# Value scratch and v_diag ordered by head, with one transfer for two groups, in a gated cross-attention and feed-forward kernel

## The chip, the core and the metric

The kernel runs on one core of a Trainium2 chip. The metric is the device time of one execution in microseconds (us). Five engines work side by side: TensorE (PE, with its weight loads shown apart as PEld), VectorE (DVE), ScalarE (ACT), GpSimd (POOL) and SyncE (SP). In this kernel SP computes nothing: it issues nearly all transfers between HBM and SBUF, one after the other, in the order of its program.

## The reference

A block with 16 sequences of 512 rows and 512 columns: cross-attention with 16 heads of 32 columns over 77 context rows each, and a feed-forward part behind it, each added to the input through a tanh gate.

```python
def _L0_xattn_ref(x1, x2, Wq, bq, Wk, bk, Wv, bv, Wo, bo):
    q = x1 @ Wq.T + bq
    k = x2 @ Wk.T + bk
    v = x2 @ Wv.T + bv
    ...
    scores = jnp.einsum('bhnd,bhmd->bhnm', q, k) * scale
    attn = jax.nn.softmax(scores, axis=-1)
    o = jnp.einsum('bhnm,bhmd->bhnd', attn, v)
    o = o.transpose(0, 2, 1, 3).reshape(b, n, DIM)
    return o @ Wo.T + bo
...
x = x + jnp.tanh(g_xattn[0]) * _L0_xattn_ref(_layernorm(x, axis=-1), ctx_1024, ...)
x = x + jnp.tanh(g_ffn[0]) * _L0_ffn_ref(_layernorm(x, axis=-1), ...)
```

## The kernel before

Every matrix product runs as three passes (`matmul3`, L56): each fp32 operand is split into a high and a low part, called parts 0 and 1 below, and high by high, high by low and low by high are added up.

The program has three stages. `setup` transposes the weights and computes keys and values of all 16 batches in four rounds of four batches. Keys and values of a round go out to scratch tensors in HBM (`k_parts`, `v_parts`). `attention` handles one batch per turn, and `ffn` runs last over all batches again.

The 16 heads form four groups (g = 0 to 3) of four heads. For the product of probabilities and values, the four heads of a group are laid on a block diagonal, `v_diag`, of 4 x 77 = 308 rows in three pieces of 128 partitions, so that one set of nine matmuls (`value_product`) gives 128 columns of the output for 512 rows. Groups 0 and 2 start at row 0 of their block diagonal, groups 1 and 3 at row 52, since a pair of groups shares the transposed probabilities. A head that lies across a border of 128 rows needs two transfers, so a group needs six (`pieces`), and a batch 24. Each of the six brings one head's rows, both parts, in runs of 32 numbers (128 bytes).

A turn of attention has four slots, each with the scores of one group of this batch and with the value product of the group two slots earlier: slot 0 and slot 1 finish groups 2 and 3 of the batch before, slots 2 and 3 finish groups 0 and 1 of this one. Turns 2 to 13 are a loop over pairs of turns; the other turns are written out. In SP's program a slot is: reload a tile of the residual (L793), load the next batch's keys for this group (L254, four transfers), at slot 2 load `x_in` (L790), store a finished tile (L801, which waits for VectorE's gated output, L1062), then wait for the slot's value product and load the group's values for the next batch (`load_values`, L260). A group's values are thus loaded right after its last use, a whole turn ahead of the next one. GpSimd adds the output bias to each reloaded residual tile (L855) between its normalisations of probabilities (L844). For batch 0 GpSimd issues the 24 value loads itself, in `setup`.

In `setup`, ScalarE writes the high part of the values into `v_pair` (L518, `values_hi`), VectorE the low part (L594, `values_lo`), and SP stores `v_pair` to `v_parts` (L352).

Of the kernel before, what the change touches and what calls it, by code (L numbers as in the profile page):

```python
# [30 lines left out]
F32 = mybir.dt.float32  # L31
# [5 lines left out]
P = 128  # L37
# [45 lines left out]
def gated_attention_ffn_kernel(nc, x, ctx_in, g_xattn, g_ffn, wq, bq, wk, bk, wv, bv, wo, bo,  # L83
# [27 lines left out]

    x1 = nc.dram_tensor("x1_scratch", [B, N, D], F32).ap()
    k_parts = nc.dram_tensor("k_scratch", [B, G, P, 2, M], F32).ap()
    v_parts = nc.dram_tensor("v_scratch", [B * M, 2, D], F32).ap()

    ctx_rows = ctx_in.rearrange("b m d -> (b m) d")
    x_tiles = x.rearrange("b (t p) d -> b p t d", p=P)
# [4 lines left out]
    with ExitStack() as whole:  # L122
# [104 lines left out]
        woT = [sb(att, f"woT{i}", [P, KT, D], F32R) for i in range(2)]  # L227
        qT = [[sb(att, f"qT{s}_{i}", [P, N], F32R) for i in range(2)] for s in range(2)]
        k_diag = sb(att, "k_diag", [P, G, 2, GC], F32R)
        v_diag = sb(att, "v_diag", [P, G, 2, NC, P], F32R)  # L230
        cleared = sem(whole, "cleared")
        keys_loaded = [sem(whole, f"keys_loaded{g}") for g in range(G)]
        values_loaded = [sem(whole, f"values_loaded{g}") for g in range(G)]

        first_keys_loaded = sem(whole, "first_keys_loaded")
        first_values_loaded = sem(whole, "first_values_loaded")
# [17 lines left out]
                queue.dma_start(k_diag[rows, g, :, j * M:(j + 1) * M].bitcast(F32), k_parts[b, g, rows])\  # L254
                  .then_inc(loaded, 16)

        def load_values(queue, b, g, loaded):
            for j, c, p0, m0, n in pieces[g % 2]:
                cols = slice(g * P + j * DH, g * P + (j + 1) * DH)
                queue.dma_start(v_diag[p0:p0 + n, g, :, c, j * DH:(j + 1) * DH].bitcast(F32),  # L260
                                v_parts[bass.ds(M * b + m0, n), :, cols]).then_inc(loaded, 16)

        def setup():
            with ExitStack() as st:  # L264
# [7 lines left out]
                ctxT = [sb(st, f"ctxT{i}", [P, KT, ROWS], F32R) for i in range(2)]  # L272
                kT = sb(st, "kT", [P, G, CB, 2, M], F32R)
                v_sum = [sb(st, f"v_sum{j}", [P, D]) for j in range(RT)]
                v_pair = [sb(st, f"v_pair{j}", [P, 2, D], F32R) for j in range(RT)]
                work = [sb(st, f"phase_work{i}", [P, FT]) for i in range(4)]

                wk_loaded = [sem(st, f"wk_loaded{kt}") for kt in range(KT)]
# [53 lines left out]
                @block.sync  # L332
                def _(sp):
                    def load_weight(i, w):
                        sp.dma_start(w_raw[i][:, :, :], w.rearrange("(t p) k -> p t k", p=P))\
                          .then_inc(weights_loaded[i], 16)

                    def load_context(r):
                        for j in range(RT):
                            sp.dma_start(ctx_raw[0:v_rows(j), j, :], ctx_rows[bass.ds(ROWS * r + P * j, v_rows(j))])\  # L340
                              .then_inc(ctx_loaded, 16)

                    def store_keys(r):
                        for g in range(G):
                            sp.wait_ge(proj_split, G * r + g + 1)
                            sp.dma_start(k_parts[bass.ds(CB * r, CB), g].rearrange("b p t m -> p b t m"),
                                         kT[:, g, :, :, :].bitcast(F32)).then_inc(k_stored[g], 16)

                    def store_values(r):
                        for j in range(RT):  # L350
                            sp.wait_ge(v_split, RT * r + j + 1)
                            sp.dma_start(v_parts[bass.ds(ROWS * r + P * j, v_rows(j))],  # L352
                                         v_pair[j][0:v_rows(j), :, :].bitcast(F32)).then_inc(v_stored[j], 16)

                    for kt in range(KT):
                        sp.dma_start(w_raw[0][:, :, kt * P:(kt + 1) * P],
                                     wk.rearrange("(t p) k -> p t k", p=P)[:, :, kt * P:(kt + 1) * P])\
                          .then_inc(wk_loaded[kt], 16)
                    load_context(0)
                    load_weight(1, wv)  # L360
                    sp.dma_start(x_in[:, :, :], x_tiles[0]).then_inc(x_loaded, 16)
                    load_weight(2, wq)
                    sp.dma_start(bv_rows[:, :], bv.rearrange("(a d) -> a d", a=1).to_broadcast([P, D]))\
                      .then_inc(bv_loaded, 16)
                    load_weight(3, wo)
                    sp.wait_ge(t_full, CTX0_AT + KT)
                    load_context(1)
                    store_keys(0)
                    store_values(0)
                    with sp.Fori(1, ROUNDS - 1) as r:  # L370

                        sp.wait_ge(t_full, ctx_at(r) + KT)
                        load_context(r + 1)
                        store_keys(r)
                        store_values(r)
                    store_keys(ROUNDS - 1)
                    sp.wait_ge(t_full, X_AT + KT)
                    sp.dma_start(x_in[:, :, :], x_tiles[1]).then_inc(x_loaded, 16)
                    store_values(ROUNDS - 1)
                    for stored in k_stored + v_stored:  # L380
                        sp.wait_ge(stored, 16 * ROUNDS)

                @block.gpsimd
                def _(pool):
# [4 lines left out]
                                       base=0, pattern=[[-1, P]], channel_multiplier=1).then_inc(ident_ready, 1)  # L389

                    pool.memset(k_diag[:, :, :, :].bitcast(F32), 0.0)
                    pool.memset(v_diag[:, :, :, :, :].bitcast(F32), 0.0).then_inc(cleared, 1)
                    rstd_of(pool, 1)

                    pool.wait_ge(cleared, 1)
# [2 lines left out]
                        load_keys(pool, 0, g, first_keys_loaded)  # L398
                    for j in range(RT):
                        pool.wait_ge(v_stored[j], 16)  # L400
                    for g in range(G):
                        load_values(pool, 0, g, first_values_loaded)

                @block.tensor
                def _(pe):
# [88 lines left out]
                def _(act):  # L494
# [18 lines left out]
                    def values_hi(r, j):  # L513
                        act.wait_ge(v_summed, RT * r + j + 1)
                        if not (isinstance(r, int) and r == 0):
                            act.wait_ge(v_stored[j], 16 * r)
                        n = v_rows(j)
                        act.activation(v_pair[j][0:n, 0, :], v_sum[j][0:n, :], ACT.Copy).then_inc(v_hi, 1)  # L518

                    row = 0  # L520
                    for vec in (b1, phases, w_real, w_imag, bq, bk):
# [42 lines left out]
                def _(dve):  # L564
# [26 lines left out]
                    def values_lo(r, j):  # L591
                        n = v_rows(j)
                        dve.wait_ge(v_hi, RT * r + j + 1)
                        dve.tensor_tensor(v_pair[j][0:n, 1, :], v_sum[j][0:n, :], v_pair[j][0:n, 0, :].bitcast(F32),  # L594
                                          ALU.subtract).then_inc(v_split, 1)

                    steps = [0]
# [82 lines left out]
        def attention(st):  # L680
# [107 lines left out]
            def _(sp):  # L788
# [14 lines left out]
                def turn(b, parity, place):  # L803
                    for g, s in enumerate(slots_of(b, place)):
# [14 lines left out]
                                load_x(x_tiles[b + 2])  # L819
                        if s.output:  # L820
                            store_y(s.output[0], s.output[1], s.output[2])
                        if s.finish and place != AFTER and not (place == LAST and g >= 2):
                            sp.wait_ge(m_full, s.values[0])
                            load_values(sp, s.back[0] + 1, s.back[1], values_loaded[s.back[1]])

                sp.dma_start(bo_rows[:, :], bo.rearrange("(a d) -> a d", a=1).to_broadcast([P, D])).then_inc(bo_loaded, 16)
                for tile in range(NT):
# [49 lines left out]
            def _(pe):  # L877
# [46 lines left out]
                def value_product(b, g, n, bank, probs_split):  # L924
                    pe.wait_ge(t_split, probs_split)
                    if isinstance(b, int) and b == 0:
                        pe.wait_ge(first_values_loaded, 16 * PIECES * G)
                    else:
                        pe.wait_ge(values_loaded[g], 16 * PIECES * b)
                    pe.wait_ge(m_split, n - 2)  # L930
                    for c in range(NC):
                        mm = matmul3(pe, m_bank[bank][:, :], lambda p: v_diag[:, g, p, c, :],
                                     lambda p: probsT[p][:, g % 2 * (NC - 1) + c, :], c == 0, c == NC - 1)
                    mm.then_inc(m_full, 1)

# [494 lines left out]
```

## Time and profile before

| | |
|---|---|
| time, median of 3 runs | 2258.82 us (2257.52 to 2259.79) |
| span of the profiled execution, first to last instruction | 2257.7 us |
| TensorE busy | 2212.9 us, 98% of the span |
| VectorE, ScalarE, GpSimd busy | 1412.5, 1210.5, 407.9 us |
| granted TensorE clock, mean | 0.995 |
| packets under 512 bytes, of all | 66128 of 136690 |

The profile page gives no time of the profiled execution beside its span; the median of the runs stands 1.1 us above that span. Setup lasts to about 99.7 us of the span, attention to about 825.7 us, and the feed-forward stage takes the rest. Engines named with a q (SPq, PEq) are their sequencers; a transfer on SPq is the time that its issue took.

### The profile page before, as it was taken

How to read it: one execution, taken by the hardware profiler on the slowest of the kernel's cores; microseconds unless marked ns; L12 is line 12 of the kernel's file. 1: busy time of each engine (PE TensorE's matmuls, PEld its weight loads, DVE VectorE, ACT ScalarE, POOL GpSimd, SP SyncE). 2: the span in 40 equal slices, each digit the busy share in tenths (PEclk: the TensorE clock that was granted, in tenths of full speed). 3: DMA queues.
4: the chain of work that ended last, by engine and by line, in shares of the span. 5: the costliest groups of instructions: out<-in, count | busy, mean ns of one | idle time of the engine just before them, and what ended most of it. 6: DMA issues, size and time to landing. Idle time of an engine off the chain costs nothing.

```text
span 2257.7 us, 33637 instructions
## 1 busy us (share of the span) xinstructions
PE 2212.9 (98%) x10625; PEld 1850.6 (82%) x10625; DVE 1412.5 (63%) x2536; ACT 1210.5 (54%) x3571; POOL 407.9 (18%) x341
## 2 busy tenths in 40 slices
PE   8989999999999989999999999999999999999999
PEld 6778888888888877888888888888888888888887
DVE  5566776676677648656656556566565565665654
ACT  3477777776777746444444444444444444444443
POOL 5133333333333311101101011011011010110110
PEclk9999999999999999999999999999999999999999
DMA  7513222322322232101101101101011011011010
GB/s 228 178 33 99 80 84 77 103 80 79 93 86 81 83 134 86 55 19 38 56 19 37 56 19 37 56 0 56 19 37 56 19 37 56 19 37 53 3 38 19
DMA packets 136690, 137.92 MB, mean 61 GB/s; under 512 B 66128, under 2 KB 80988, under 8 KB 136586
## 3 DMA queue, kind: packets, MB, share of 16 engines
q1 hardware_dynamic: 134810, 136.16, 18.8%
q0 software_dynamic: 1344, 0.64, 0.2%
q14 instruction: 77, 0.63, 0.1%
q8 instruction: 27, 0.44, 0.1%
q10 hardware_dynamic: 432, 0.04, 0.0%
HBM read 93.13 MB, written 43.65 MB: 61 GB/s over the span
## 4 chain that ended last, share of the span: by engine, by line
PE 62%; DVE 1%; ACT 1%; issue 0%; ACTq 0%
PE m_bank L56 30%; PE pair_bank L56 30%; PE t_bank L1230 1%; DVE w_split L1332 0%; DVE hidden L1359 0%; ACT relu L1292 0%; DVE turns L1355 0%; ACT hidden L1301 0%; ACT turns L1303 0%; DVE stats L170 0%; DVE relu L1342 0%; DVE sine L1352 0%; ACT L1308 0%; ACT sine L1308 0%; ACT w_split L1288 0%
## 5 line engine op out<-in xcount | busy, mean ns | idle before, releaser
L56 PE MATMUL m_bank<-xT,w_split 128*128 128x512 f32 x3072 | 743.6, 391 | 4.0 <-DVE w_split L1332 4.0
L56 PE MATMUL pair_bank<-w_split,relu 128*128 128x512 f32 x3072 | 738.5, 389 | 2.0 <-DVE relu L1342 1.9
L56 PEld LDWEIGHTS pair_bank<-w_split,relu 128*128 128x128 f32 x3072 | 576.1, 188 | 123.6 <-issue 2.3
L56 PEld LDWEIGHTS m_bank<-xT,w_split 128*128 128x128 f32 x3072 | 576.3, 188 | 123.1 <-DVE w_split L1332 4.4
L1308 ACT ACTIVATE sine<-turns 128x512 f32<-128x512 f32 x256 | 161.8, 632 | 383.6 <-DVE turns L1355 383.6
L1292 ACT ACTIVATE relu<-hidden 128x512 fp32r<-128x512 f32 x256 | 161.9, 632 | 371.3 <-PE m_bank L56 286.2
L995 ACT ACTIVATE exps<-pair_bank,exp_bias 128x77 f32<-128x77 f32 x1024 | 318.7, 365 | 70.0 <-DVE exp_bias L1041 69.8
L1342 DVE SCALAR_TENSOR_TENSOR relu<-hidden,relu 128x512 fp32r<-128x512 f32 x256 | 180.9, 707 | 265.8 <-ACT relu L1292 265.8
L1359 DVE SCALAR_TENSOR_TENSOR hidden<-sine,sine_gain,hidden 128x512 f32<-128x512 f32 x256 | 197.1, 770 | 170.0 <-ACT sine L1308 170.0
L190 POOL TENSOR_TENSOR rstd<-var_eps,minus_half 128x4 f32<-128x4 f32 x32 | 38.2, 1195 | 1220.0 <-DVE var_eps L186 1220.0
L995 ACT ACTIVATION_READ_ACCUMULATOR exps<-pair_bank,exp_bias 128x1 f32 x1024 | 252.9, 247 | 0.0
L844 POOL TENSOR_TENSOR probs<-exps,exp_inv 128x616 f32<-128x616 f32 x128 | 155.9, 1218 | 351.5 <-DVE exp_inv L1046 351.5
L1355 DVE TENSOR_TENSOR turns<-turns,sine 128x512 f32<-128x512 f32 x256 | 191.8, 749 | 8.8
L56 PE MATMUL m_bank<-xT,wqT 128*128 128x512 f32 x768 | 190.6, 397 | 0.0
L56 PE MATMUL m_bank<-woT,oT 128*128 128x512 f32 x768 | 186.0, 392 | 0.0
L1352 DVE TENSOR_SCALAR sine<-turns 128x512 f32<-128x512 f32 x256 | 121.9, 476 | 97.4 <-ACT turns L1303 97.4
L1301 ACT ACTIVATE hidden<-m_bank,columns 128x512 f32<-128x512 f32 x256 | 171.9, 671 | 4.9 <-PE m_bank L56 4.9
L1303 ACT ACTIVATE turns<-m_bank,turns_phase 128x512 f32<-128x512 f32 x256 | 173.6, 678 | 0.0
L56 PEld LDWEIGHTS m_bank<-woT,oT 128*128 128x128 f32 x768 | 144.1, 188 | 31.1
L56 PEld LDWEIGHTS m_bank<-xT,wqT 128*128 128x128 f32 x768 | 142.0, 190 | 27.2
L56 PE MATMUL m_bank<-probsT,v_diag 128*128 128x512 f32 x576 | 146.2, 398 | 3.1 <-DVE probsT L1031 3.1
L56 PE MATMUL pair_bank<-k_diag,qT 128*128 128x308 f32 x768 | 127.6, 316 | 5.1 <-PEq L264 3.0
(118 smaller groups left out, 1953.6 us busy)
## 6 DMA issues: line engine op xcount, KB each, us to landing
x_in<-in_x_dram SPq DMA_DIRECT2D x16, 1024.0 KB, 5.3
residual<-in_x_dram SPq DMA_DIRECT2D x64, 256.0 KB, 2.6
x_scratch<-residual SPq DMA_DIRECT2D x64, 256.0 KB, 2.0
x_in<-x_scratch SPq DMA_DIRECT2D x16, 1024.0 KB, 5.6
residual<-x_scratch SPq DMA_DIRECT2D x64, 256.0 KB, 3.3
out_dram<-residual SPq DMA_DIRECT2D x64, 256.0 KB, 2.1
w_chunk<-in_L_ffn_W_dram SPq DMA_DIRECT2D x16, 512.0 KB, 3.6
k_scratch<-kT SPq DMA_DIRECT2D x16, 308.0 KB, 4.7
```

The costliest lines, as they stand in the source:

```text
L56: mm = pe.matmul(out, stationary(s), moving(m), start=first and n == 0, stop=last and n == len(PASSES) - 1)
L190: pool.tensor_tensor(rstd[:, :], var_eps[:, :], minus_half[:, :], ALU.pow).then_inc(rstd_ready, 1)
L844: pool.tensor_tensor(probs[g // 2][:, HALF * half:HALF * (half + 1), g % 2 * GC:(g % 2 + 1) * GC] .rearrange("p n (h m) -> p n h m", m=M), ...
L995: e = act.activation(exps[half][:, n, h * M:(h + 1) * M], pair_bank[half][:, n, h * M:(h + 1) * M], ACT.Exp, bias=exp_bias[half][:, i:i + ...
L1292: act.activation(relu[f % 2][0][:, :], hidden[f % 2][:, :], ACT.Relu).then_inc(relu_hi, 1)
L1301: act.activation(hidden[f % 2][:, :], m_bank[f % 2][:, :], ACT.Identity, bias=b1_col[:, f % FT:f % FT + 1])
L1303: act.activation(turns[:, :], m_bank[f % 2][:, :], ACT.Identity, scale=0.1 / TWO_PI, bias=turns_phase[:, f % FT:f % FT + 1]).then_inc(h_re ...
L1308: act.activation(sine[:, :], turns[:, :], ACT.Sin, scale=TWO_PI_BELOW).then_inc(sine_ready, 1)
L1342: dve.scalar_tensor_tensor(out=relu[f % 2][1][:, :], in0=hidden[f % 2][:, :], scalar=0.0, in1=relu[f % 2][0][:, :].bitcast(F32), op0=ALU.m ...
L1352: dve.tensor_scalar(sine[:, :], turns[:, :], ROUND_MAGIC, ROUND_MAGIC, ALU.add, ALU.subtract)\
L1355: dve.tensor_tensor(turns[:, :], turns[:, :], sine[:, :], ALU.subtract).then_inc(part_ready, 1)
L1359: dve.scalar_tensor_tensor(out=hidden[f % 2][:, :], in0=sine[:, :], scalar=sine_gain[:, f % FT:f % FT + 1], in1=hidden[f % 2][:, :], op0=A ...
```

## The change

The scratch tensor of the values gets the order row, head of the pair, group of the pair and part, column, where a pair is groups 0 and 2 or groups 1 and 3. The eight head places hold the four heads of the first pair, then the four of the second. One head's rows of both groups of a pair and of both parts are then one run of 512 bytes per row in HBM, and one transfer brings them. `v_diag` is indexed by g % 2 and g // 2. `load_values` takes the pair (`second`) instead of the group, issues six transfers for it, and is called only at slots 0 and 1, for the batch of this turn, where before it was called at all four slots. With the six pieces of a pair that is 12 transfers a batch, 24 before, as the order of instructions shows too. ScalarE and VectorE write `v_pair` in runs of 32 numbers instead of one run of 512.

```diff
-    v_parts = nc.dram_tensor("v_scratch", [B * M, 2, D], F32).ap()
+    v_parts = nc.dram_tensor("v_scratch", [B * M, 2 * HG, 2 * G // 2, DH], F32).ap()
...
-        v_diag = sb(att, "v_diag", [P, G, 2, NC, P], F32R)
+        v_diag = sb(att, "v_diag", [P, 2, G // 2, 2, NC, P], F32R)
...
-        def load_values(queue, b, g, loaded):
-            for j, c, p0, m0, n in pieces[g % 2]:
-                cols = slice(g * P + j * DH, g * P + (j + 1) * DH)
-                queue.dma_start(v_diag[p0:p0 + n, g, :, c, j * DH:(j + 1) * DH].bitcast(F32),
-                                v_parts[bass.ds(M * b + m0, n), :, cols]).then_inc(loaded, 16)
+        def load_values(queue, b, second, loaded):
+
+            for j, c, p0, m0, n in pieces[second]:
+                queue.dma_start(v_diag[p0:p0 + n, second, :, :, c, j * DH:(j + 1) * DH]
+                                .rearrange("p g s d -> p (g s) d").bitcast(F32),
+                                v_parts[bass.ds(M * b + m0, n), HG * second + j]).then_inc(loaded, 16)
+
+        def by_head(row):
+
+            return row.rearrange("p (g h d) -> p g h d", g=G // 2, d=DH)
+
+        def part(pair, s):
+
+            return pair.rearrange("p h (g s) d -> p g h s d", s=2)[:, :, :, s, :]
...
-                    for g in range(G):
-                        load_values(pool, 0, g, first_values_loaded)
+                    for second in range(2):
+                        load_values(pool, 0, second, first_values_loaded)
...
-                        act.activation(v_pair[j][0:n, 0, :], v_sum[j][0:n, :], ACT.Copy).then_inc(v_hi, 1)
+                        act.activation(part(v_pair[j][0:n, :, :, :], 0), by_head(v_sum[j][0:n, :]), ACT.Copy)\
+                           .then_inc(v_hi, 1)
...
-                        if s.finish and place != AFTER and not (place == LAST and g >= 2):
+                        if s.finish and place != AFTER and g < 2:
                             sp.wait_ge(m_full, s.values[0])
-                            load_values(sp, s.back[0] + 1, s.back[1], values_loaded[s.back[1]])
+                            load_values(sp, b, g, values_loaded[g])
...
-                        pe.wait_ge(values_loaded[g], 16 * PIECES * b)
+                        pe.wait_ge(values_loaded[g % 2], 16 * PIECES * b)
```

SP in the loop over turns, slot 2 from the load of `x_in` on, before: the store of the tile, then the wait for the value product and the first of six value transfers (ISA and REGISTER_ALU rows are waits and address arithmetic).

```order
L790 DMA x_in<-in_x_dram 128x4x512
L801 ISA [waits m_split_a]
L801 DMA x_scratch<-residual 128x512
L823 REGISTER_ALU
L260 ISA [waits m_full_a]
L260 DMA v_diag<-v_scratch 77x2x32
```

The same place after the change: slot 3's reload of the residual follows the store at once.

```order
L801 DMA x_in<-in_x_dram 128x4x512
L812 ISA [waits m_split_a]
L812 DMA x_scratch<-residual 128x512
L807 REGISTER_ALU
L804 ISA [waits x1_stored0]
L804 DMA residual<-in_x_dram 128x512
```

Six value transfers are gone from slot 2, and six from slot 3 in the same way. SP at the end of slot 0, before:

```order
L801 DMA x_scratch<-residual 128x512
L823 REGISTER_ALU
L260 ISA [waits m_full_a]
L260 DMA v_diag<-v_scratch 77x2x32
L260 ISA
L260 DMA v_diag<-v_scratch 51x2x32
```

And after, where the place in the program and the waits are the same, and each transfer is twice as wide:

```order
L812 DMA x_scratch<-residual 128x512
L834 REGISTER_ALU
L260 ISA [waits m_full_a]
L260 DMA v_diag<-v_scratch 77x4x32
L260 ISA
L260 DMA v_diag<-v_scratch 51x4x32
```

What moved is the load for group 0 (and likewise group 1): it was issued at slot 2 of the turn before its use, and is now issued at slot 0 of the same turn, two slots ahead of its use.

## Rows read from the trace of the kernel before

**Rows 1.** Busy time by stretch: columns us, PE, PEld, DVE, ACT, POOL, clock, DMA, GB/s

```profile
0.00:99.70 99.70, 88.67 (x477) 70.45 (x477) 52.64 (x107) 36.27 (x70) 32.39 (x50) 1.00 0.65 200
99.70:187.00 87.30, 75.48 (x397) 64.71 (x397) 57.81 (x125) 64.29 (x308) 28.64 (x26) 0.94 0.26 79
...
453.60:542.50 88.90, 86.47 (x465) 73.87 (x464) 63.80 (x130) 63.09 (x297) 31.76 (x26) 0.99 0.29 86
...
631.40:720.30 88.90, 88.90 (x483) 76.56 (x482) 65.73 (x136) 66.13 (x316) 32.01 (x27) 1.00 0.30 86
...
825.70:2257.70 1432.00, 1424.20 (x6384) 1179.54 (x6384) 858.74 (x1390) 665.00 (x1101) 121.46 (x80) 1.00 0.11 39
sum 2257.70, PE 2212.93 PEld 1850.63 DVE 1412.48 ACT 1210.54 POOL 407.92; mean PE 221.29 PEld 185.06 DVE 141.25 ACT 121.05 POOL 40.79
```

**Rows 2.** Timeline, ACT and PE where the loop goes back: start, duration, idle before

```profile
448.26 1.08 ACT L987 ACTIVATE probsT<-t_bank 128x512 fp32r<-128x512 f32 x2 [2.44 <-issue]
...
449.63 0.66 PE L895 MATMUL t_bank<-ident,probs 128*128 128x128 f32 x4 [1.88 <-DVE probsT L1031]
```

**Rows 3.** Waits over the whole span: us in total, times, longest

```profile
POOL residual L855 <- DMA residual<-in_x_dram: 76.0, 42, 9.0
...
ACT probsT L987 <- issue: 11.7, 5, 2.5
```

**Rows 4.** Busy time by stretch, the 8 us behind another such place

```profile
537.00:545.00 8.00, 6.03 (x23) 4.70 (x22) 5.04 (x10) 4.87 (x21) 2.48 (x2) 0.79 0.18 50
```

**Rows 5.** Timeline of SP's queue, slots 3 and 0 around its loop branch

```profile
449.75 5.68 SPq L260 DMA_DIRECT2D v_diag<-v_scratch  x6
458.47 0.36 SPq L793 DMA_DIRECT2D residual<-in_x_dram  x1
459.16 2.95 SPq L254 DMA_DIRECT2D k_diag<-k_scratch  x4
462.42 0.38 SPq L801 DMA_DIRECT2D x_scratch<-residual  x1
463.08 6.06 SPq L260 DMA_DIRECT2D v_diag<-v_scratch  x6
```

**Rows 6.** Timeline, value products of slots 0, 2 and 3, and slot 0's gated output

```profile
455.64 2.24 PE L56 MATMUL m_bank<-probsT,v_diag 128*128 128x512 f32 x9
...
457.28 0.75 DVE L1062 SCALAR_TENSOR_TENSOR residual<-m_bank,tanh_g,residual 128x512 f32<-128x512 f32 x1
...
478.88 2.33 PE L56 MATMUL m_bank<-probsT,v_diag 128*128 128x512 f32 x9
...
489.09 2.24 PE L56 MATMUL m_bank<-probsT,v_diag 128*128 128x512 f32 x9
```

**Rows 7.** Line L260: min/median/max ns; all; one of 1 row; one of 77; landing

```profile
L260 SPq DMA_DIRECT2D v_diag<-v_scratch x360: 620/822/946, 129.4 to 782.8; - x180
...
L260 SPq DMA_DIRECT2D v_diag<-v_scratch x1: 666/666/666, 139.5 to 139.5; - x1
...
L260 SPq DMA_DIRECT2D v_diag<-v_scratch x1: 866/866/866, 140.2 to 140.2; - x1
...
DMA to landing us min/median/max: 1.8/3.2/4.2
```

**Rows 8.** Timeline of setup: GpSimd's value loads, and the end

```profile
42.57 17.33 POOL L260 DMA_DIRECT2D v_diag<-v_scratch  x24 [2.15 <-DMA v_scratch<-v_pair]
...
95.54 0.68 DVE L594 TENSOR_TENSOR v_pair<-v_sum,v_pair 52x512 fp32r<-52x512 f32 x1 [0.70 <-ACT v_pair L518]
96.88 0.69 ACT L560 ACTIVATE qT<-m_bank,columns 128x512 fp32r<-128x512 f32 x1 [1.37 <-PE m_bank L56]
...
99.80 3.41 PE L56 MATMUL pair_bank<-k_diag,qT 128*128 128x308 f32 x12 [2.96 <-PEq L264]
```

**Rows 9.** Costliest groups by shape: count, busy us, mean ns, idle before

```profile
L580 DVE SCALAR_TENSOR_TENSOR kT<-m_bank,columns,kT 128x308 fp32r<-128x308 f32 x16 | 8.6, 538 | 15.5 <-ACT kT L510 15.5
...
L574 DVE TENSOR_TENSOR ctxT<-pair_bank,ctxT 128x308 fp32r<-128x308 f32 x8 | 3.8, 473 | 1.1 <-ACT ctxT L503 0.8
```

More of the change, by code:

```diff
@@ L229, in gated_attention_ffn_kernel @@
         k_diag = sb(att, "k_diag", [P, G, 2, GC], F32R)
-        v_diag = sb(att, "v_diag", [P, G, 2, NC, P], F32R)
+        v_diag = sb(att, "v_diag", [P, 2, G // 2, 2, NC, P], F32R)
         cleared = sem(whole, "cleared")
         keys_loaded = [sem(whole, f"keys_loaded{g}") for g in range(G)]
-        values_loaded = [sem(whole, f"values_loaded{g}") for g in range(G)]
+        values_loaded = [sem(whole, f"values_loaded{i}") for i in range(2)]
         first_keys_loaded = sem(whole, "first_keys_loaded")
@@ L274, in setup @@
                 v_sum = [sb(st, f"v_sum{j}", [P, D]) for j in range(RT)]
-                v_pair = [sb(st, f"v_pair{j}", [P, 2, D], F32R) for j in range(RT)]
+                v_pair = [sb(st, f"v_pair{j}", [P, 2 * HG, G, DH], F32R) for j in range(RT)]
                 work = [sb(st, f"phase_work{i}", [P, FT]) for i in range(4)]
@@ L352, in store_values @@
                             sp.dma_start(v_parts[bass.ds(ROWS * r + P * j, v_rows(j))],
-                                         v_pair[j][0:v_rows(j), :, :].bitcast(F32)).then_inc(v_stored[j], 16)
+                                         v_pair[j][0:v_rows(j), :, :, :].bitcast(F32)).then_inc(v_stored[j], 16)
                     for kt in range(KT):
@@ L391, in _ @@
                     pool.memset(k_diag[:, :, :, :].bitcast(F32), 0.0)
-                    pool.memset(v_diag[:, :, :, :, :].bitcast(F32), 0.0).then_inc(cleared, 1)
+                    pool.memset(v_diag[:, :, :, :, :, :].bitcast(F32), 0.0).then_inc(cleared, 1)
                     rstd_of(pool, 1)
@@ L593, in values_lo @@
                         dve.wait_ge(v_hi, RT * r + j + 1)
-                        dve.tensor_tensor(v_pair[j][0:n, 1, :], v_sum[j][0:n, :], v_pair[j][0:n, 0, :].bitcast(F32),
+                        dve.tensor_tensor(part(v_pair[j][0:n, :, :, :], 1), by_head(v_sum[j][0:n, :]),
+                                          part(v_pair[j][0:n, :, :, :], 0).bitcast(F32),
                                           ALU.subtract).then_inc(v_split, 1)
@@ L926, in value_product @@
                     if isinstance(b, int) and b == 0:
-                        pe.wait_ge(first_values_loaded, 16 * PIECES * G)
+                        pe.wait_ge(first_values_loaded, 16 * PIECES * 2)
                     else:
-                        pe.wait_ge(values_loaded[g], 16 * PIECES * b)
+                        pe.wait_ge(values_loaded[g % 2], 16 * PIECES * b)
                     pe.wait_ge(m_split, n - 2)
                     for c in range(NC):
-                        mm = matmul3(pe, m_bank[bank][:, :], lambda p: v_diag[:, g, p, c, :],
+                        mm = matmul3(pe, m_bank[bank][:, :], lambda p: v_diag[:, g % 2, g // 2, p, c, :],
                                      lambda p: probsT[p][:, g % 2 * (NC - 1) + c, :], c == 0, c == NC - 1)
```

## The prediction, made before the changed kernel ran

> **What bounds the kernel now.** I read the busy time by stretch first, because a share over the whole span hides which stage has room. TensorE works 1424.2 of 1432.0 us in the feed-forward stage, where nothing of the change runs, and in attention 86.5 to 88.9 us of each 88.9 us, which is one pass of the loop, two turns [rows 1]. One pass (the last, which has no branch back behind it) has no gap at all. So a pass costs what its matmuls cost, plus a small gap.
>
> Next I asked what ends the gap. In the timeline it is one place in each pass: TensorE waits 1.88 us for VectorE's `probsT`, VectorE for ScalarE, and ScalarE resumes after 2.44 us in which it waited for nothing that the profile shows [rows 2]. This happens five times, 11.7 us on ScalarE in all [rows 3], and the loop has six passes, so five branches back; it comes with the branch, and not with data. After one of the five the clock falls: in 8 us behind it the mean is 0.79, so it was at its half level (1.2 of 2.4 GHz) for about 0.21 x 8 x 2 = 3.4 us, 1.7 us of work lost [rows 4]. No wait of TensorE for a value transfer is among them.
>
> Last I read SP, the engine that the change relieves. It hardly waits in the loop; it runs late. The gated output that lets it store slot 0's tile ends at 457.28 + 0.75 = 458.03 us [rows 6], and the store is issued at 462.42, then six value transfers take 6.06 us [rows 5]. A busy, late queue is still no bound: the time moves only if somebody who is late for TensorE waits for it.
>
> **The change, part by part.** *SP's issues.* A batch falls from 24 value transfers to 12. Six take 5.7 to 6.1 us now [rows 5], so 12 fewer save 11.7 us of SP per turn if one of the new costs what one costs now. The new ones have twice the runs per row. A piece of 1 row (2 runs) took 666 ns and one of 77 rows (154 runs) 866 ns [rows 7], so 154 runs more should add some 0.20 us, and six would take 6.06 + 6 x 0.20 = 7.3 us. That is an estimate from those two rows. The bounds are 6.06 us (no cost of width) and 12.1 us (cost in proportion). I take 7.3, since the trace's pair of rows is far from proportion. SP then saves about 9.3 us of a 44.4 us turn. On the path that sets the end this is worth 0, because TensorE's gaps are not SP's.
>
> *The value loads come later.* Groups 0 and 1 were loaded a turn ahead and are now loaded in the turn that uses them; this adds a wait for TensorE if they are late. Slot 0's value product ends at 455.64 + 2.24 = 457.88, the gated output at 458.03 [rows 6]; SP stores the tile and starts the six transfers 0.66 us later (462.42 to 463.08 [rows 5]), at 458.7 if it is no longer late. They end at 466.0, and with the longest landing, 4.2 us [rows 7], the data is there at 470.2. Slot 2's value product starts at 478.88 [rows 6]: 8.7 us to spare. For slot 1, SP goes on with a reload (458.47 to 459.16, 0.69 us), the keys (3.26 us to the store at 462.42) and a store (0.66 us) [rows 5], starts at 470.6, ends at 477.9, and the data is there at 482.1, before slot 3's product at 489.09 [rows 6]: 7.0 us to spare. Cost 0. Queued behind these six on SP are the next slot's residual reload and keys, needed a slot and a turn later.
>
> *What goes earlier.* With no value loads in slots 2 and 3, SP catches up there, and residual tiles and `x_in` are asked for earlier. GpSimd's waits for residual tiles (76.0 us, 42 times [rows 3]) shrink. GpSimd's probabilities behind them wait for VectorE's `exp_inv` anyway, and TensorE's only loop gap starts at ScalarE, so I count 0.
>
> *Setup.* GpSimd issues 12 loads instead of 24; the 24 end at 42.57 + 17.33 = 59.9 us [rows 8], 40 us before attention starts, so this is hidden. The twelve ScalarE and twelve VectorE writes of `v_pair` change from one run of 512 to runs of 32. No row has runs of 32. The nearest has runs of 77: VectorE's `kT` takes 538 ns, a plain write of as many elements 473 ns [rows 9], and that includes another operation, so 0 to 0.07 us each. Only the last tile's can reach the end. VectorE ends it at 95.54 + 0.68 = 96.2 and waits for ScalarE's `qT`, which ends at 96.88 + 0.69 = 97.6 [rows 8]; 1.35 us of cover. Its store is behind it, so the bounds are 0 and, if that store then ended the stage, some 0.2 us. I take 0.
>
> *DMA work.* The bytes are the same, the runs in SBUF stay 128 bytes, and the DMA engines are busy 0.29 of the loop [rows 1]. 0.
>
> **Sum:** 0 on a span of 2257.7 us. The median of the runs is 1.1 us above that span, so 2258.8 us. What can move without a new cause are the five gaps (each can come out a few tenths longer or shorter, 1.5 us together) and the half clock (one more or one less, 1.7 us). With the 0.2 us of setup this gives 2255 to 2263 for the case "nothing on the path".
>
> **The rivals.** *Faster: SP is what stretches the gaps.* If the value transfers under way at the branch delay ScalarE there, all five gaps could go: the pass without one has TensorE busy for all of its 88.9 us [rows 1]. Five of about 1.8 us and the 1.7 us of the half clock are 10.7 us: 2248. For it: SP is issuing or landing value transfers around the branch, and after the change none runs there. Against it: ScalarE's pause shows no releaser among the transfers [rows 2], and five pauses of about 2.3 us each are too alike for a collision. The Trainium skill (DMA: Bandwidth & Descriptors, Rules for kernel authors) says to coalesce many small transfers, since below 64 KB one pays mostly overhead; by that rule the change must help, but the trace shows that overhead on SP and not on TensorE.
>
> *Slower: SP's branch meets ScalarE's.* SP is so late now that its own branch back, the gap from 449.75 + 5.68 = 455.43 to 458.47 us with nothing shown [rows 5], falls 9.6 us behind ScalarE's, which starts at 448.26 - 2.44 = 445.8 [rows 2]. With SP on time it goes back right after slot 3's store, about 444.5, so its 3.0 us run to 447.5 and cover 1.7 us of ScalarE's pause. If the two share what they wait for, each of the five pauses grows by up to 1.7 us, 8.5 us in all, and the four that kept the full clock may now lose it, 4 x 1.7 = 6.8 us: 2267 to 2274. The point from which it decides: ScalarE's pauses must rise from 2.3 to over 3 us. The Trainium skill (Runtime: NRT & Kernel Launch, Instruction fetch mechanics) says that a taken branch out of the loaded window has to fetch its target by DMA before the engine goes on, and that each sequencer drives its own DMA queue; the pauses of rows 2 and 5 look like the first, and the second speaks against a collision.
>
> *Slower: TensorE waits for values.* It decides at slot 3: between 458.7 and 489.09 lie two sets of six, 4.6 us of other issues and a landing of 4.2 us, so the wait begins when six take over 10.8 us, 1.8 us each. In proportion to the runs it is 2.0 us each, and the wait 2.6 us in each of 15 turns: 39 us, 2298. The two pieces of rows 7 speak against it.
>
> *The change doesn't relieve SP:* issue time doubles and halving the count wins nothing, but without the wait above. Then SP stays late and the time is again 2258.8; it lies in the first case.
>
> **How the numbers follow.** Nothing on the path 0.77; the gaps go 0.11; the branches meet 0.08; the value wait 0.03; a cost in setup or at the loop's start that I don't see 0.01. A measurement of this kernel can tell about 0.2%, 4.5 us, from no change: below 2254.3 is faster, above 2263.3 slower. So faster 0.11, same 0.77, slower 0.12. The predicted time is that of the first case, 2258.8. Its own range, 2255 to 2263, holds about 0.77; to leave out no more than 0.2 I reach part of the way to the two cases about the branch: 2253 to 2265. The case of the value wait stays outside.
>
> **What would show it right or wrong.** In the profile after: 180 value transfers on SP, each 0.85 to 1.1 us; stores in slots 2 and 3 issued within a microsecond of the gated output; GpSimd's residual waits well under 76 us; no wait of TensorE on `v_diag`; passes of 88.9 us with five ScalarE pauses near 2.3 us. The forecast is wrong if these pauses change by more than 0.7 us, if half clocks appear at several of them, or if a value product is preceded by an idle time that ends with a DMA.

## The result, and the profile after

The changed kernel takes 2252.66 us (median of 7 runs, 2250.76 to 2253.55); the kernel before, run beside it, takes 2258.82. The ratio is 0.9972 with a 95% interval of 0.9962 to 0.9983: faster by 0.28%, about 6 us. The forecast was no change. The profiled span is 2248.7 us against 2257.7. Two executions far off all others (4562.95 us of the kernel before and 5746.55 us of the kernel with 60 waits below) are left out of medians and ratios.

Where the time went is seen pass by pass. Busy time by stretch (columns as in [rows 1]) of the kernel before, fourth and fifth pass of the loop:

```profile
449.60:539.30 89.70, 87.28 (x472) 74.61 (x472) 64.59 (x131) 63.90 (x300) 31.76 (x26) 1.00 0.29 85
539.30:629.30 90.00, 88.19 (x472) 75.92 (x472) 61.66 (x131) 63.53 (x300) 31.77 (x26) 0.98 0.30 86
```

The same view of the changed kernel, the same two passes, the last pass and the feed-forward stage:

```profile
444.80:533.10 88.30, 86.61 (x472) 74.80 (x472) 61.65 (x131) 63.45 (x300) 31.38 (x26) 1.00 0.32 86
533.10:621.20 88.10, 86.69 (x473) 74.84 (x473) 61.70 (x131) 63.43 (x300) 31.40 (x26) 1.00 0.30 86
621.20:707.60 86.40, 86.40 (x472) 74.84 (x473) 61.90 (x131) 63.33 (x300) 31.41 (x26) 1.00 0.31 86
...
817.00:2248.70 1431.70, 1423.87 (x6384) 1179.23 (x6384) 858.72 (x1390) 664.98 (x1101) 121.48 (x80) 1.00 0.12 39
```

The passes with a branch go from 89.7 and 90.0 to 88.3 and 88.1 us; the last pass, without one, takes 86.4. The feed-forward stage is as long as in [rows 1]. TensorE runs the same 10,625 matmuls in the same order in both, so they can be laid side by side by number: the six passes lose 4.6 us. Another 3.0 us lie in the first 15 us of the start-up; whether they belong to the change is asked below.

SP first. The value transfers in the changed kernel (line L260: min/median/max ns, then all landings), to be read against [rows 7]:

```profile
L260 SPq DMA_DIRECT2D v_diag<-v_scratch x180: 258/312/850, 143.4 to 772.4; - x180
...
DMA to landing us min/median/max: 3.6/4.1/5.0
```

A transfer with twice the data takes SP 312 ns, not 822. The timeline around slot 0 (start, duration) shows what that does to SP:

```profile
452.46 0.75 DVE L1073 SCALAR_TENSOR_TENSOR residual<-m_bank,tanh_g,residual 128x512 f32<-128x512 f32 x1
...
453.42 0.37 SPq L812 DMA_DIRECT2D x_scratch<-residual  x1
...
454.06 2.77 SPq L260 DMA_DIRECT2D v_diag<-v_scratch  x6
...
457.01 0.36 SPq L804 DMA_DIRECT2D residual<-in_x_dram  x1
```

The gated output ends at 453.21 and its store is issued 0.2 us later; in [rows 5, 6] it was 4.4 us later. Six transfers take 2.77 us. SP now waits for others. In one stretch of the loop, from 359 to 447 us, the kernel before has no wait of SP at all; the changed kernel has five kinds of them, 38.9 us in all, the two longest being (us, times, longest):

```profile
SPq L812 <- DVE residual L1073: 16.8, 6, 6.9
SPq L804 <- DMA x_scratch<-residual: 12.9, 4, 5.0
```

The same two over the whole span:

```profile
SPq L812 <- DVE residual L1073: 146.7, 49, 9.1
SPq L804 <- DMA x_scratch<-residual: 102.9, 32, 5.4
```

And the two waits of [rows 3]:

```profile
POOL residual L866 <- DMA residual<-in_x_dram: 14.7, 3, 9.1
...
ACT probsT L998 <- issue: 10.5, 5, 2.2
```

GpSimd's waits for residual tiles fall from 76.0 to 14.7 us, ScalarE's five pauses from 11.7 to 10.5. What this has to do with TensorE shows first in a place that the forecast never looked at. Timeline of the kernel before, slot 0 of the fourth pass:

```profile
461.16 1.29 POOL L855 TENSOR_TENSOR residual<-residual,bo_rows 128x512 f32<-128x512 f32 x1 [1.66 <-DMA residual<-in_x_dram]
461.17 1.30 DVE L1041 TENSOR_SCALAR exp_bias<-peak 128x8 f32<-128x8 f32 x1
...
462.51 0.33 ACT L995 ACTIVATE exps<-pair_bank,exp_bias 128x77 f32<-128x77 f32 x1 [3.01 <-DVE exp_bias L1041]
```

`exp_bias` has 8 columns and takes 0.17 us as a rule. Here it starts 0.01 us after GpSimd's bias add and ends as that add ends, and ScalarE's exponentials wait 3.01 us. The add stands there because the residual tile has just landed, late. In the kernel before 13 `exp_bias` of the loop take over 0.4 us; in the changed kernel none. The groups' totals (count, busy us, mean ns), before:

```profile
L1041 DVE TENSOR_SCALAR exp_bias<-peak 128x8 f32<-128x8 f32 x128 | 31.3, 245 | 4.4
```

and after:

```profile
L1052 DVE TENSOR_SCALAR exp_bias<-peak 128x8 f32<-128x8 f32 x128 | 23.1, 180 | 4.4
```

The Trainium skill (SBUF — State Buffer, SBUF: two separate sides) says that VectorE, in an operation in a 2-port perf mode or with two SBUF inputs, and GpSimd share one pair of ports, which the one that starts first keeps for its whole instruction. The timeline agrees: the add starts first, and the hold ends with it, at 462.47 and 462.45 us. That `exp_bias` runs in such a mode is not shown here.

The second place is the branch. DMA activity in the first microsecond of ScalarE's pause of [rows 2] (queue: packets, MB, share of 16 engines), kernel before:

```profile
q1 hardware_dynamic: 137, 0.26, 75.4%
q14 instruction: 1, 0.01, 1.9%
```

The same microsecond at the same branch of the changed kernel:

```profile
q14 instruction: 1, 0.01, 2.6%
q1 hardware_dynamic: 2, 0.00, 0.1%
```

One instruction packet goes in this microsecond of either kernel, and in the kernel before it shared the DMA engines with 137 packets of data. ScalarE's pauses there are 2.44 and 2.00 us.

### The profile page after: what moved, and what is told of

The parts are those of the page before. It is cut to its first block, busy times and chain, and to the rows that moved or that the text cites. A ratio compares the mean times of both kernels' runs of the same rounds, so it can differ in the third digit from the quotient of the medians.

```text
span 2248.7 us, 33133 instructions
## 1 busy us (share of the span) xinstructions
PE 2207.9 (98%) x10625; PEld 1849.5 (82%) x10625; DVE 1404.2 (62%) x2536; ACT 1209.1 (54%) x3571; POOL 397.8 (18%) x329
## 4 chain that ended last, share of the span: by engine, by line
PE 62%; DVE 1%; ACT 1%; issue 0%; ACTq 0%
PE m_bank L56 30%; PE pair_bank L56 30%; PE t_bank L1241 1%; DVE w_split L1343 0%; DVE hidden L1370 0%; ACT relu L1303 0%; DVE turns L1366 0%; ACT hidden L1312 0%; ACT turns L1314 0%; DVE stats L170 0%; DVE relu L1353 0%; DVE sine L1363 0%; ACT sine L1319 0%; ACT L1319 0%; ACT w_split L1299 0%
```

## The experiments

Four theories. **A**: SP's own pace, about 90 us a pass against TensorE's 88, makes it late, and that reaches TensorE (**A1** by the held `exp_bias`, **A2** at the branches). **B**: the gain is in the setup or the layout. **C/E**: it is the transfers themselves, in number or in flight. **D**: it is the length of SP's program. The table collects all profiles of kernels that branch five times, one execution of each. The lag is the largest distance of SP's store from the end of the gated output in the loop; held is the number of `exp_bias` in the loop over 0.4 us; the pauses are ScalarE's five, in us. The last three columns are the loop's time over the changed kernel's in us, split by matmul number into the 28 matmuls around each branch, the stretches that the record of the granted clock shows at half (3.4 us each), and the rest. Some expectations below reckon with 0.7 to 1.5 us for the rest in the kernel before; by this split it is 1.7 and 1.1.

```
kernel            ratio to before (95%)     lag us  held  pauses  branch  half clk  rest
before            -                           6.4    13    11.7    1.3     1.6      1.7
before again      0.9995 (0.9986-1.0004)      6.5    12    12.4    1.9     1.6      1.1
other exp_bias    1.0002 (0.9993-1.0012)      6.4     9    11.1    0.8     0.0      5.2
add later         0.9989 (0.9980-0.9998)     10.1     0    11.2    0.8     0.0      0.0
24 contiguous     0.9976 (0.9967-0.9986)      2.2     0    11.9    1.4     0.0      0.0
12 narrow         0.9977 (0.9967-0.9987)      2.1     0    10.7    0.2     0.0      0.0
changed + loads   0.9981 (0.9972-0.9990)      1.4     0    11.7    1.2     1.6      0.1
changed again     0.9967 (0.9956-0.9978)      0.8     0    10.7    0.3     0.0      0.0
changed + 60      0.9979 (0.9970-0.9989)      1.4     0    10.6    0.1     0.0      0.0
changed + 135     0.9996 (0.9987-1.0004)      8.1    15    11.6    1.1     1.6      1.6
+ 135, add later  0.9992 (0.9983-1.0001)      8.6     0    11.5    1.0     1.6      0.1
```

**Both kernels profiled again**, with no edit.

> The kernel before, unchanged, profiled a second time, to see which of its features repeat. Theory A (SP's own pace, about 90 us a pass against TensorE's 88.1, makes it late; late residual tiles let GpSimd's bias add fall on VectorE's exp_bias): the growth of SP's lag and the held exp_bias of the middle passes come back, passes of 89 to 90 us from the third on; median 2258.8. Theory B (the gain lies ahead of the loop, in the setup): the passes may be anything, but the loop starts at the same time after the span's start as in the first profile, some 3 us later than in the changed kernel.

> The changed kernel, unchanged, profiled a second time. Theory A: loop passes of 87.9 to 88.3 us again, no long exp_bias in the loop, no half clock in it, SP's stores within 0.8 us of the gated output, median 2252 to 2253. The first 15 us of the start-up, 3 us shorter in its first profile than in that of the kernel before, may come out either way: they are taken for chance. Theory B (the setup's new layout): they are short again, and in every kernel with that layout.

Medians 2257.28 and 2251.73 us. Lag, held `exp_bias`, long passes and a half clock in the loop come back in the one (the half clock one branch earlier than in the first profile) and stay away in the other. The loops differ by 4.6 less 0.3 us again. The start-up does not repeat: the 28th matmul comes 9.3 and 9.6 us after the first here, 10.7 and 7.7 in the first profiles, and between 7.6 and 11.7 in the kernels below, with either layout. So the 3 us are scatter, not B's gain.

**Relief without the layout**: the kernel before without the loads of slots 2 and 3.

```diff
-                        if s.finish and place != AFTER and not (place == LAST and g >= 2):
+                        if s.finish and place != AFTER and g < 2:
...
-                    else:
+                    elif g >= 2:
                         pe.wait_ge(values_loaded[g], 16 * PIECES * b)
```

> The kernel before without the value loads of slots 2 and 3, those of groups 0 and 1, in every turn: these two groups keep the values of batch 0, so part of the computation is left out. 12 narrow transfers a batch, old layout, old setup. Theory A (SP's lateness): SP is relieved by about 10 us a turn, like in the changed kernel, so 2252 to 2254, with GpSimd's residual waits down from 76 to below 25 us and no held exp_bias in the loop. Theory B (layout and setup): 2258 to 2260. Theory C (value transfers under way around the branch stretch ScalarE's pause): also faster, but by shorter gaps at the branches alone, some 1.3 us: 2257.

2253.38 us. GpSimd's residual waits:

```profile
POOL residual L855 <- DMA residual<-in_x_dram: 14.4, 3, 8.9
```

The loop is that of the changed kernel within 0.3 us, with the old layout, setup and 0.82 us an issue. B falls.

**The layout without the halving**: the changed kernel with one transfer for each group.

```diff
-                queue.dma_start(v_diag[p0:p0 + n, second, :, :, c, j * DH:(j + 1) * DH]
-                                .rearrange("p g s d -> p (g s) d").bitcast(F32),
-                                v_parts[bass.ds(M * b + m0, n), HG * second + j]).then_inc(loaded, 16)
+                for pair in range(2):
+                    queue.dma_start(v_diag[p0:p0 + n, second, pair, :, c, j * DH:(j + 1) * DH].bitcast(F32),
+                                    v_parts[bass.ds(M * b + m0, n), HG * second + j, 2 * pair:2 * pair + 2])\
+                        .then_inc(loaded, 16)
```

> The changed kernel's layout and its placing of the loads, but one transfer for each group: 24 a batch, 12 at each of slots 0 and 1, each with runs of 256 bytes in DRAM. Theory A: the time hangs on what an issue takes. If each takes 0.31 us as the wide ones of the changed kernel do, SP saves all the same and the time stays at 2252 to 2254; if each takes 0.82 us as before, SP is late again and the time is 2257 to 2260, with GpSimd's residual waits near 76 us. Theory B (layout and setup): 2252 to 2254, whatever SP does. Twelve issues of 0.82 us in one slot would also bring slot 2's values some 3 us later, still before they are read.

2255.50 us, a little over the range expected. Its issues:

```profile
L261 SPq DMA_DIRECT2D v_diag<-v_scratch x360: 247/312/1611, 148.5 to 781.2; - x180
```

As many transfers as before, each with the same rows and a destination of the same form, twelve at each of slots 0 and 1 in place of six at each of four. The source differs: the two parts of a row lie in one piece of 256 bytes, where they were two of 128. That takes an issue from 822 to 312 ns, and not SP's being less busy: in the kernel without the loads of slots 2 and 3, where SP is in time too, an issue takes 824 ns. The halving comes on top. The loop loses 1.4 us, all of it at the branches, though SP is not late: its store of slot 3 is issued between 1.2 us before ScalarE's pause begins and 0.3 us after, in the changed kernel 1.7 us before.

**The hold.** First, another form of the held instruction, in the kernel before:

```diff
-                    dve.tensor_scalar(exp_bias[half][:, :], peak[half][:, :], -SCALE, None, ALU.mult)\
+                    dve.tensor_tensor(exp_bias[half][:, :], peak[half][:, :], minus_scale[:, :], ALU.mult)\
```

> The kernel before with exp_bias computed by a product of two tiles (with a tile that holds the constant) in place of a product with a constant. Nothing else is changed, so SP stays as late as before and GpSimd's add still falls on exp_bias. Theory A: if the hold belongs to the form of VectorE's instruction, all exp_bias now take about 0.2 us with no long ones, and the part of the gain that comes through the hold is there: 2255 to 2257; the rest (longer branch gaps, the half clock) stays. If the product of two tiles is held as well, the time is 2258 to 2260. Theory C (the branch gaps carry the gain): 2258 to 2260 in either case.

2259.10 us and inconclusive: the product of two tiles is held as well (9 times), and in this kernel, where a new tile stands ahead of others, the output products come every 233 ns and not every 229, the value products every 234, not 230. These steps are most of the 5.2 us in its last column; why they are longer stays open. Second, the add is moved out of the way:

```diff
+                        if s.score:
+                            pool.wait_ge(bias_ready, 2 * G * b + 2 * g + 2)
                         if place != FIRST:
                             add_bias(b - 1, g)
```

> The kernel before; GpSimd's bias add only waits, in each slot, until VectorE has written the exp_bias of both halves. SP's work and lateness are as before. Theory A1 (the way goes through the held exp_bias): no long exp_bias in the loop, and what lies between the branches gains the 0.7 to 1.5 us that separate the kernel before from the changed one there; if the half clock of the third or fourth pass hangs on the hold too, it goes as well, another 1.7 us: 2255 to 2257. Theory A2 (a late SP reaches TensorE in another way, at the branches): exp_bias short, the half clock and the branch gaps of 10.4 to 11.1 us in all stay, 2257 to 2259.

2256.29 us. No `exp_bias` in the loop is held, the rest falls from 1.7 and 1.1 us to 0.0, and no half clock came, while SP's lag grew to 10 us. So the hold is one way from SP to TensorE. The pauses stay at 11.2 us: it is not the only one.

**Lateness without a transfer**: waits on SP that are long satisfied, in the changed kernel, 60 and then 135 a slot; and 135 with the add moved as above.

```diff
                             load_values(sp, b, g, values_loaded[g])
+                        if place == MIDDLE:
+                            for _ in range(135):
+                                sp.wait_ge(bo_loaded, 16)
```

> The changed kernel with 60 more waits on SP in each slot of turns 2 to 13, all on a semaphore that has long had its value: more instructions in SP's program, but no transfer, and nobody waits for them. Theory D (a longer program on SP has more code brought in by the instruction queue, also around the branch, and that lengthens ScalarE's pause there): the instruction queue carries more than the changed kernel's 50 packets again, the five pauses, 10.5 and 10.7 us in the changed kernel's two profiles, are back at 11.1 to 12.4, and the time is 2253 to 2256. Theory E (it is the number of transfers): pauses and time as in the changed kernel, 2251 to 2253. In both SP's stores stay within 3 us of the gated output and no exp_bias in the loop is held.

> The changed kernel with 135 more waits in each slot of turns 2 to 13 on SP, on a semaphore that has long had its value. 480 of them took up 18.4 us of a pass, 38 ns each, so 1080 make SP's pass about 90 us, as in the kernel before, without one transfer more. Theory A (lateness is enough): SP's stores fall behind by up to 4 to 6 us, exp_bias is held in several slots, the passes lose 0.7 to 1.5 us between the branches, perhaps 1.7 us by a half clock as well; ScalarE's pauses stay near 10.6 us since the transfers are as in the changed kernel: 2253 to 2257. Theory E (only the transfers count): no loss, 2251 to 2253.

> The same as the kernel with 135 waits a slot, and GpSimd's bias add waits in each slot until VectorE has written both exp_bias. SP is just as late. Theory A1 (lateness costs by way of the held exp_bias alone): no long exp_bias in the loop, passes of 88.0 to 88.3 us as in the changed kernel, 2251 to 2253. Theory A2 (a late SP reaches TensorE in another way too): the passes between the branches stay as long as in the kernel with the waits alone, 2253 to 2257.

With 60: 2254.70 us as a median, which lies in D's range, but its profile shows the changed kernel's loop within 0.1 us and pauses of 10.6 us, with 83 packets on the instruction queue against 50. So this profile, of a run of 2253.35 us, speaks against D. It is the only one that does: in the other eleven profiles of kernels that branch five times, 76 to 97 such packets go with pauses over 11 us, and 50 or 51 with pauses under 11. What set the median of this kernel 1.3 us above its profiled run stays open. With 135: 2259.64 us, the kernel before's time and more than the 2253 to 2257 expected. SP waits for almost nothing from 359 to 447 us, the length of a pass:

```profile
SPq L804 <- DMA x_scratch<-residual: 1.1, 1, 1.1
```

and 15 `exp_bias` are held:

```profile
L1055 DVE TENSOR_SCALAR exp_bias<-peak 128x8 f32<-128x8 f32 x128 | 33.3, 260 | 4.4
```

The time of the kernel before is back without one transfer more. For the hold, lateness is thus enough. The pauses rose to 11.6 us where I had expected 10.6: a late SP issues its ordinary residual and key transfers around the start of each pause, from 1.8 us before to 1.1 us after it, where the changed kernel issues nothing between its store, 1.7 us before, and its reload, 0.6 us after. That the longer program (96 packets) has no part in these pauses is not shown. With the add moved: 2257.81 us, no hold, the rest 0.1, but the branches' 1.0 us and a half clock remain. A1 alone is too little: what is left of the loss lies at the branches, as A2 says, if the longer program has no part in it.

**Traffic without lateness**: the changed kernel with 20 narrow loads a turn into a tile that nobody reads.

```diff
+                    for i, (j, c, p0, m0, n) in enumerate(pieces[g % 2][:n_fill]):
+                        sp.dma_start(spare[p0:p0 + n, (0, 4, 8, 14)[g] + i, :, :],
+                                     v_parts[bass.ds(M * b + m0, n), HG * (g % 2) + j, 0:2])\
+                          .then_inc(filled[g], 16)
```

> The changed kernel with 20 narrow loads a turn more on SP, into a tile that nobody reads (4, 4, 6 and 6 at slots 0 to 3, in turns 1 to 14), so that SP's work is again about what it was before; wide transfers, new layout and setup stay. Theory A (SP's lateness is the cause): SP's stores come 4 to 6 us behind the gated output again, GpSimd's residual waits go back to 60 to 80 us, ten or more exp_bias in the loop take 0.4 us and more, the loop loses 3 to 5 us: 2256 to 2259. If a load of this form takes only 0.3 us, SP keeps pace, and then 2252 to 2254 is what the same theory expects. Theory B (the layout or the setup brings the gain): 2252 to 2254 although SP is late.

2255.59 us. It missed its aim: such a load takes 0.3 us, so SP stays in time, and nothing is held. But the pauses are 11.7 us, a half clock is back and the loop loses 2.9 us. Over the twelve profiles of kernels with five branches, the DMA engines are busy with data for 0.01 to 0.14 of the pause's first microsecond where the five sum to 10.5 to 10.7 us, and for 0.23 to 0.50 where they sum to 11.1 to 12.4; the coefficient of correlation over the 60 pauses is 0.71. The share is that of the five pauses on average. That transfers at the branch lengthen the pause is so far a correlation; no run moved them alone.

**Fewer branches**: the changed kernel with four turns a pass, then both kernels with the middle turns written out.

```diff
-                with eng.Fori(2, B - 3, 2) as b:
-                    turn(b, 0, MIDDLE)
-                    turn(b + 1, 1, MIDDLE)
+                for b in range(2, B - 2):
+                    turn(b, b % 2, MIDDLE)
```

> The changed kernel with four turns in a pass of the loop in place of two: three passes, two branches back, not five. If a branch costs TensorE what the gap shows beyond its ordinary step (1.4 to 1.7 us each in the changed kernel), three fewer save 4.5 us: 2248 to 2249. If the longer pass makes each pause longer (more code to bring in, 3 us and more), it gains nothing: 2251 to 2254. If instructions of the longer program have to be fetched along the way, pauses appear on engines at other places and the time is above 2254.

> The changed kernel with its 12 middle turns written out, so that there is no branch back at all. Each of the five gaps at the branch costs TensorE some 1.5 us over an ordinary step; with four turns in a pass two of them were left. No branch: 7.5 us less than the changed kernel, 2244 to 2246. If the code of the straight program, which no branch brings in, has to be waited for in other places, less is won: 2246 to 2250, with pauses that end with nothing shown on ScalarE or TensorE in the middle turns.

> The kernel before with its 12 middle turns written out. It loses the branch gaps as well, but keeps SP's 24 issues of 0.82 us. SP's own branch, some 3 us a pass, goes too, so SP needs about 87 us for two turns where TensorE needs 86.5. Theory A (lateness by way of the held exp_bias): SP falls behind only slowly, a few exp_bias are held in the last turns, and the kernel is within 2 us of the changed one written out: 2245 to 2248. Theory F (the narrow transfers cost TensorE something of their own, away from the branch): the 5 to 6 us between the two kernels stay: 2250 to 2252.

2248.45 and 2244.46 us (the first of their expectations) and 2243.73 us, a little below its own: ratios to the kernel before of 0.9951 (0.9937 to 0.9965), 0.9931 (0.9917 to 0.9945) and 0.9930 (0.9916 to 0.9944). Written out, TensorE has no gap left; the kernel before in this form:

```profile
443.40:530.00 86.60, 86.60 (x475) 74.98 (x474) 61.29 (x132) 63.47 (x301) 31.45 (x26) 1.00 0.33 88
```

and its SP:

```profile
450.48 0.35 SPq L800 DMA_DIRECT2D x_scratch<-residual  x1
450.88 5.18 SPq L260 DMA_DIRECT2D v_diag<-v_scratch  x6
456.11 0.52 SPq L792 DMA_DIRECT2D residual<-in_x_dram  x1
```

The 24 narrow transfers are still there at 0.82 us each, but without its own branch and the address moves between issues SP is never more than 0.6 us late, and the whole difference between the two kernels is gone: their loops agree within 0.01 us. Narrow transfers cost TensorE nothing where SP keeps pace and no branch is there. Either written-out form beats both kernels by more than the change did.

## Why the prediction was wrong

**What bounds the kernel** was read rightly as far as it went: the passes cost their matmuls plus the gap at the branch, and five gaps, 8.7 us of the changed kernel's loop, are what writing it out won back. But it looked at one pass for idle TensorE and took the five gaps and the half clock as given. Its stretches of 88.9 us in [rows 1] are equal cuts of the loop and not passes: the first five passes of the kernel before grow from 88.2 to 90.0 us, and the last takes 86.7, while SP's lag grows to 6.4 us; reading all six would have shown it.

**"On the path that sets the end this is worth 0, because TensorE's gaps are not SP's"** is the step that failed: the gain came through SP, 6.2 us and not 0. SP's lateness, put back by waits, costs the whole gain (0.9996). SP, about 90 us a pass, was slower than TensorE: at slot 0 its lag is 0.2, 1.8 and 3.7 us in the first three passes, and it has hardly a wait in the loop. A queue that never waits is itself a pace, whoever waits for it.

**"What goes earlier ... I count 0"** failed with it. GpSimd's residual waits did shrink as said (76.0 to 14.7 us), but I asked only who waits for GpSimd's results. The add's cost is its hold on VectorE: 1.7 and 1.1 us between the branches in the two profiles, and moving it gave 0.11% (0.02 to 0.20).

**The issues** were mis-sized, by the wrong variable. I scaled by runs and had 7.3 us for six, at least 6.06; in the loop most sets take 2.77 or 3.26. Contiguity in DRAM sets it, which the pair of pieces in [rows 7] couldn't show, since both had 128-byte runs.

**The faster rival** had the second mechanism, transfers around the branch, but all or nothing: 10.7 us. The gaps are shorter by 1.3 and 1.9 us than in the two profiles of before, and did not go. I held against it that five pauses were "too alike for a collision"; the pauses of the two profiles of before run from 2.1 to 2.9 us, those of the changed kernel from 2.0 to 2.4. The Trainium skill (Runtime: NRT & Kernel Launch, Instruction fetch mechanics) has a taken branch wait for a DMA of its target where that is not in the loaded window. The traces agree: all 60 pauses have at least one instruction packet in them (nine of the ten in the first two profiles just one), and without branches the ratio is 0.9931.

**The slower rivals** did not come. The value wait: none of TensorE's waits names `v_diag`. SP's branch beside ScalarE's: the pauses fell, though SP is on time; but SP's own pause at the branch (440.16 to 442.00 us at the third) covers only 0.56 us of ScalarE's, where 1.7 was reckoned with, so this rival was hardly put to the test. **Setup** cost nothing that the start-up's scatter lets one see. The lower end of the first case, 2255, counted shorter gaps and a missing half clock as scatter of the same kernel; here both came with the change, and the hold, at which the forecast put nothing, on top.

Of the 6 us, 4.6 are placed: the branches (1.3 and 1.9 in the two profiles), a half clock in the loop (1.6), the hold (1.7 and 1.1). The half clock came in five of the eight profiles whose pauses sum to over 11 us, behind a branch each time, and in none of the four below. What sets it off stays open, as does the rest of the 6 us. The hold is shown by moving the add; what lengthens the pauses, transfers or the longer program, is argued.

## What to carry to other kernels

An engine or queue that shows hardly a wait over a whole loop has a pace of its own: compare it with the bound engine's, pass by pass, before calling its work hidden. When something off the path is late, ask also what it then runs beside: a late operation can hold another engine's small one, and late transfers may meet a branch. And a few microseconds of pauses at a branch are best removed with the branch.

## What was not expected of the hardware

- The source's contiguity sets what SP spends on an issue: 822 ns with two pieces of 128 bytes a row, 312 with one of 256, with the same number of transfers and a destination of the same form.
- An 8-column operation of VectorE (0.17 us) is held for up to 1.30 us by a GpSimd add that started 0.01 us earlier, as a product with a constant and as a product of two tiles. `peak`, which reads PSUM, is not held. The timeline of the kernel with 135 waits shows both: `peak` starts with the add and takes its usual 0.79 us, `exp_bias` behind it ends 0.03 us after the add, at 408.36.

```profile
407.05 0.79 DVE L1052 TENSOR_REDUCE peak<-pair_bank 128x8 f32<-128x616 f32 x1
407.05 1.28 POOL L869 TENSOR_TENSOR residual<-residual,bo_rows 128x512 f32<-128x512 f32 x1 [1.74 <-DMA residual<-in_x_dram]
407.87 0.49 DVE L1055 TENSOR_SCALAR exp_bias<-peak 128x8 f32<-128x8 f32 x1
```

- A satisfied wait costs SP 38 ns: with 480 of them in a pass its waits for others, from 359 to 447 us, fall from 38.9 to 20.5 us.
